# More probability tiles transposed by DMA, another PSUM bank beside PV, and a new order of units at the ends

### What does this kernel compute?

```python
# attention: q, k, v = x @ Wq, x @ Wk, x @ Wv, in blocks of 512 tokens; kc, vc: block before + own block
scores = jnp.einsum('bnqhd,bnkhd->bhnqk', qb, kc) * scale
scores = scores + bias[None, :, None]
scores = jnp.where(mask[None, None], scores, -1e+30)     # 0 <= distance < 512
m = jnp.maximum(scores.max(axis=-1), s)                  # s: the head's sink
p = jnp.exp(scores - m[..., None])
denom = p.sum(axis=-1) + jnp.exp(s - m)
out = jnp.einsum('bhnqk,bnkhd->bnqhd', p, vc) / denom
x = _layernorm(x + out @ Wo)
# FFN: base = x @ weight.T; probs = softmax(x @ router_w.T); the top 2 of 8 experts, of rank 16
expert_out = jnp.einsum('ner,ne,eor->no', Ax, w_dense, lora_B) * SCALING
x = _layernorm(x + base + expert_out)
```

### What was edited?

- Of head 0, all odd steps from 8 to 103 are transposed by DMA, where only those with c = 1 were: 48 tiles for 24. They take their slots in turns of three over two steps each, and the first load of Wo, which lands in those slots, waits for the last of them.
- In turns of the loop in which PV runs, the companion unit uses bank 1 in place of bank 3. The shares of a unit that run ahead of a transposition are changed.
- At the start, the tables of pair 0 stand ahead of the second group of projections, and those have fixed banks and another order.
- At the end of the attention, the four whole output units come first and the four that consist of one matmul after them.
- In the FFN, router, transposes and low-rank matmuls stand at other places between the main matmuls, and half of the second normalisation goes to ScalarE.

```diff
--- before.py
+++ after.py
@@ -470,12 +470,12 @@
 
     def pslot(u, hh):
         if hh == 0 and by_dma(u, 0):
-            return WO0 + 656 * (u // 4 % 3)
+            return WO0 + 656 * (u // 2 % 3)
         return PB[hh][u % PBN[hh]]
 
     def by_dma(u, hh):
         if hh == 0:
-            return steps[u][2] == 1 and 8 <= u < 104
+            return steps[u][2] % 2 == 1 and 8 <= u < 104
         return 4 <= u < 120
 
     slot_user = {}
@@ -698,12 +698,12 @@
     def norm2(t):
         ls = LNS[t]
         rs = ln_scales(t, 5 if t == 7 else 4)
-        spans = (("V", 0, 1024), ("V", 1024, 2048))
+        spans = (("S", 1024, 2048), ("V", 0, 1024))
         if t == 7:
             spans = (("S", 1216, 2048), ("V", 0, 640), ("V", 640, 1216))
-            shift = put("V", lambda v: v.scalar_tensor_tensor(
-                out=f(ls + 68, [1, 1]), in0=f(ls + 60, [1, 1]), scalar=-1.0,
-                in1=f(ls + 64, [1, 1]), op0=ALU.mult, op1=ALU.mult), after=[rs], mark=True)
+        shift = put("V", lambda v: v.scalar_tensor_tensor(
+            out=f(ls + 68, [1, 1]), in0=f(ls + 60, [1, 1]), scalar=-1.0,
+            in1=f(ls + 64, [1, 1]), op0=ALU.mult, op1=ALU.mult), after=[rs], mark=True)
         done = {}
         for eng, c0, c1 in spans:
             src = f(R1[t] + 2 * c0, [1, c1 - c0])
@@ -761,7 +761,10 @@
             yield 0
 
     feed.add(lambda k: in_turn(k_group(0, 0), k_group(1, 0), *(v_single(t) for t in range(4))))
-    feed.add(lambda k: in_turn(k_group(0, 1), q_group(0, 0), k_group(1, 1)))
+    feed.drain()
+    for c in range(2):
+        new_tables(0, c)
+    feed.add(lambda k: in_turn(q_group(0, 0, 5), k_group(0, 1, 6), k_group(1, 1, 0)))
     feed.drain()
 
     EARLY = [(0, 0), (1, 0), (2, 0), (0, 1)]
@@ -794,17 +797,16 @@
             _, pr, n = pending_pv.popleft()
             pv(pr, n)
             if pr == 15 and n == 0:
-                for (t, oc), (t2, oc2) in zip(LATER, EARLY):
+                for t, oc in LATER:
                     wo_unit(t, oc)
-                    wo_unit(t2, oc2, NI - 1, NI)
+                for t, oc in EARLY:
+                    wo_unit(t, oc, NI - 1, NI)
                 for oc in (2, 3):
                     for t in range(4):
                         wo_unit(t, oc)
             return True
 
     U = len(steps) - 2
-    for c in range(2):
-        new_tables(0, c)
     window_work(0)
     feed.begin(0)
     for u in range(0, U + 1, 2):
@@ -832,12 +834,15 @@
                 load_wv(pr // 2 + 2)
             if pr == 13:
                 load_r(0, "G", [wv_done[6]])
-                load_wo(0, [tr_tok[v, 0] for v in (93, 97, 101)], width=512)
+                load_wo(0, [tr_tok[v, 0] for v in (99, 101, 103)], width=512)
         if n == 1 and c == 2:
             if pr + 1 < NPAIR:
                 window_work(pr + 1)
         feed.run()
-        feed.begin(3)
+        if c == 2:
+            pending_pv.append((m + (2 if by_dma(u, 1) else 1), pr, n))
+        with_pv = bool(pending_pv) and m >= pending_pv[0][0]
+        feed.begin(1 if with_pv else 3)
         if n == 0 and c == 0:
             next_tables(pr)
         if n == 1 and pr + 1 < NPAIR:
@@ -845,10 +850,7 @@
         turns = [(w, hh) for w in (u, u + 1) for hh in range(2) if not by_dma(w, hh)]
         if len(turns) == 1:
             normalise(u + 1)
-        share = {1: (1.0,), 2: (0.36, 0.38), 4: (0.25, 0.2, 0.25, 0.2)}[len(turns)]
-        if c == 2:
-            pending_pv.append((m + (2 if by_dma(u, 1) else 1), pr, n))
-        with_pv = bool(pending_pv) and m >= pending_pv[0][0]
+        share = {1: (0.5,), 2: (0.36, 0.33), 4: (0.25, 0.2, 0.25, 0.2)}[len(turns)]
         for w, hh in turns:
             if w == u + 1 and hh == 0:
                 normalise(w)
@@ -909,24 +911,25 @@
         router(t)
     held = [(t, 0) + ffn_main(t, 0) for t in range(2)]
     scx_transpose(0)
-    held += [(t, 0) + ffn_main(t, 0) for t in range(2, 4)]
+    held.append((2, 0) + ffn_main(2, 0))
     scx_transpose(1)
-    for h in held[:2]:
+    held.append((3, 0) + ffn_main(3, 0))
+    ffn_low(*held[0])
+    scx_transpose(2)
+    held.append((0, 1) + ffn_main(0, 1))
+    ffn_low(*held[1])
+    scx_transpose(3)
+    held.append((1, 1) + ffn_main(1, 1))
+    for h in held[2:]:
         ffn_low(*h)
-    held.append((0, 1) + ffn_main(0, 1))
-    scx_transpose(2)
-    ffn_low(*held[2])
-    held.append((1, 1) + ffn_main(1, 1))
-    scx_transpose(3)
-    for h in held[3:]:
-        ffn_low(*h)
+    y_transpose(4, 0)
     rest = [(t, oc) for oc in range(1, 4) for t in range(4)][2:]
     for idx, (t, oc) in enumerate(rest):
         ffn_low(t, oc, *ffn_main(t, oc))
-        if idx < 8:
-            y_transpose(4 + idx // 2, idx % 2)
-        if idx in (2, 4, 6, 8):
-            router(3 + idx // 2)
+        if idx < 7:
+            y_transpose(4 + (idx + 1) // 2, (idx + 1) % 2)
+        if idx in (1, 3, 5, 7):
+            router(4 + idx // 2)
         if idx >= 8:
             scx_transpose(idx - 4)
     for oc in range(2):
```

### What did one profiled run look like?

One profiled execution on the slowest core, in us unless ns is written; L12 is line 12 of the kernel. 1 busy time (PEld: TensorE's weight loads), 2 busy tenths in 40 slices (PEclk: granted clock), 3 DMA queues, 4 the chain that ended last, 5 costly groups with the idle time before them and its releaser, 6 DMA issues.

```text
span 903.1 us, 17596 instructions; the slowest of 8 cores (899.2 to 903.1 us)
## 1 busy us (share of the span) xinstructions
PE 834.0 (92%) x5757; PEld 469.7 (52%) x5757; DVE 508.5 (56%) x1300; ACT 447.4 (50%) x986; POOL 123.4 (14%) x233
## 2 busy tenths in 40 slices
PE   3489999999999999999999999998699999998995
PEld 1245565665655556546556556563344445454443
DVE  1026666666666666665666666666555536546543
ACT  2145666766766667666666675765400432042000
POOL 7001301301211121030130141002000000000000
PEclk9889999999999999999999999999889999999998
DMA  9998978887597694697898769449929485003212
GB/s 124 158 169 132 106 107 121 110 110 121 68 145 104 77 158 88 85 132 89 108 126 97 121 122 176 105 90 157 172 70 210 96 140 94 0 2 140 94 48 93
DMA packets 134730, 100.80 MB, mean 112 GB/s; under 512 B 98896, under 2 KB 122448, under 8 KB 133104
## 3 DMA queue, kind: packets, MB, share of 16 engines
q0 software_dynamic: 32544, 53.52, 41.0%
q1 hardware_dynamic: 102096, 46.15, 29.7%
HBM read 117.53 MB, written 8.49 MB: 140 GB/s over the span
## 4 chain that ended last, share of the span: by engine, by line
PE 81%; issue 5%; ACT 5%; DMA 4%; DVE 4%; POOL 1%; DVEq 0%; ACTq 0%; POOLq 0%
PE psS L379 12%; PE psS L681 9%; PE psP L392 9%; PE psS L410 9%; PE psS L562 9%; PE psP L379 6%; PE psP L410 5%; PE psT L542 5%; PE psT L516 4%; PE psS L447 4%; DMA sb<-xt 4%; ACT sb L492 3%; PE psS L392 3%; PE psP L562 2%; PE psP L681 2%
## 5 line engine op out<-in xcount | busy, mean ns | idle before, releaser
L462 DVE CUSTOM_DVE_ANT_0 sb<-psS,sb 128x640 f32<-128x640 f32 x256 | 218.8, 883 | 165.0 <-PE psS L447 94.1
L492 ACT ACTIVATE sb<-sb 128x641 bf16<-128x641 f32 x256 | 213.2, 833 | 113.7 <-DVE sb L462 106.2
L379 PE MATMUL psS<-sb 128*128 128x512 bf16 x512 | 126.1, 384 | 13.5 <-DMA sb<-xt 7.4
L681 PE MATMUL psS<-sb 128*128 128x512 bf16 (+1 forms) x448 | 99.4, 375 | 0.0
L504 DVE TENSOR_SCALAR sb<-sb 128x640 bf16<-128x640 bf16 x256 | 89.0, 389 | 14.1 <-DVE sb L500 0.5
L532 DVE COPY sb<-psT 128x640 bf16<-128x640 bf16 x108 | 53.1, 492 | 71.6 <-PE psT L516 71.6
L392 PE MATMUL psP<-sb 128*128 128x512 bf16 x384 | 88.7, 382 | 0.0
L562 PE MATMUL psS<-sb 128*128 128x512 bf16 x386 | 86.7, 379 | 0.4 <-DVE sb L462 0.4
L410 PE MATMUL psP<-sb 128*128 128x256 bf16 x736 | 86.6, 273 | 0.0
L410 PE MATMUL psS<-sb 128*128 128x256 bf16 x736 | 85.4, 273 | 1.3 <-DVE sb L462 1.3
L379 PEld LDWEIGHTS psS<-sb 128*128 128x128 bf16 x512 | 47.0, 98 | 67.7 <-issue 24.5
(11 more groups left out here) (111 smaller groups left out, 816.1 us busy)
## 6 DMA issues: line engine op xcount, KB each, us to landing
sb<-gscr SPq DMA_DIRECT2D x32, 320.0 KB, 9.5
sb<-wt POOLq DMA_DIRECT2D x4, 2048.0 KB, 17.0
sb<-wv POOLq DMA_DIRECT2D x56, 128.0 KB, 7.3
sb<-wk POOLq DMA_DIRECT2D x56, 128.0 KB, 9.5
sb<-wq POOLq DMA_DIRECT2D x56, 128.0 KB, 9.0
y<-sb SPq DMA_DIRECT2D x14, 512.0 KB, 3.6
sb<-xt POOLq DMA_DIRECT2D x12, 512.0 KB, 40.3
sb<-wo POOLq DMA_DIRECT2D x12, 512.0 KB, 22.1
```

Source lines behind the costliest of these rows:

```text
L379: tok = put("T", lambda t, i=i: t.matmul(bank_ap(bank, [1, 512]), b(WK[pr % 2] + i * 128, [1, 128]), b(XT[blk] + i * 512, [1, 512]), start ...
L462: tok = put("V", lambda v: v.tensor_tensor_reduce(out=f(SX[hh], [1, 640]), in0=p(psS[hh], T1 if c % 2 else T0, [1, 640]), in1=f(table, [1, ...
L492: e_tok[u, hh] = put("S", lambda s: s.activation(b(pslot(u, hh), [1, 641]), f(SX[hh], [1, 641]), ACT.Exp, bias=f(st + 4 * hh + 2, [1, 1]), ...
L681: put("T", lambda e, i=i: e.matmul(bank_ap(bank, [1, w]), b(AT + i * 1024 + t * 128, [1, 128]), b(WT[oc] + i * 512 + c0, [1, w]), start=(i ...
```

### What were the times without the change?

| | |
|---|---|
| median of 3 runs | 904.26 us (904.13 to 904.28) |
| the profiled execution: its own time / its span | 904.68 us / 903.1 us |
| spans of the 8 cores | 899.2 to 903.1 us |
| PE busy | 834.0 us (92%) |
| DVE busy | 508.5 us (56%) |
| ACT busy | 447.4 us (50%) |
| DMA, share of 16 engines: software queue / hardware queue | 41.0% / 29.7% |
| DMA transposes | 140, 4.4 us from issue to landing (median) |
| loads of wk, 128 KB each | 9.5 us from issue to landing (median) |

### What was expected?

The prediction took TensorE to bound the kernel from 100 to 580 us. Gains of 10.7, 4, 3 and 1 us made 18.7 us; less 2 to 3 us for DMA, it forecast 888 us, range 881 to 897.

### Did it help?

The edit saved 3.2% of the run time.

| | before | after |
|---|---|---|
| median of 4 runs each, us | 904.27 (904.13 to 906.19) | 876.71 (874.17 to 965.02) |
| ratio, with its 95% interval | 1 | 0.968 (0.9653 to 0.9708) |
| the profiled execution: its own time / its span, us | 904.68 / 903.1 | 878.33 / 876.8 |
| spans of the 8 cores, us | 899.2 to 903.1 | 868.7 to 876.8 |

The kernel became 3.2% faster. One die ran disturbed in the run of 965.02 us; here and in all experiments such runs are left out of the ratios and times. The forecast of 888 us, with a range from 881 to 897, had the direction and missed the size: it expected 16 us and 29 came.

What follows compares the result with a forecast made beforehand.

Steps and rivals of the forecast that it cites:

- The unloads that go too were VectorE's and not on the path: Middle of the kernel: the 24 dropped unloads, 0.49 us each, were VectorE's work off the path, so no gain was counted.
- 120 transposes give 10.7 us, 89 ns each: Middle of the kernel: 24 more tiles sent to DMA, five transposes each, free TensorE of 10.7 us.
- The other bank gives 4 us: Blocks with PV: the companion starts in bank 1, free earlier than bank 3; 4 us of 8.2 us of bank waits return.
- 3 us from the last turn of the attention: Around 640 us: a whole group replaces one matmul as filler before normalisation; 3 us of 8.4 us of waits are gained.
- 1 us from start and FFN: Start and FFN: earlier tables and the new order in the FFN may give 1 us together.
- DMA takes back 2 to 3 us: Middle of the kernel: 24 extra DMA transposes raise DMA's busy share to about 0.9, costing 2 to 3 us.
- The way to a slower kernel: Transposes and weight loads crowd each other; late arrivals cost 1.5 us in each of 12 pairs beyond gains, ending at 915 us.

### Why the direction was right and the size wrong

The time came out at 875.3 us, 29 us below 904.3; 16 were forecast and the range ended at 881. The median core gained 31.0 us, where the gains of the forecast add up to 18.7: tile and bank brought 21 us and not 14.7, the end of the attention 5.8 and not 3, start and FFN 4.1 and not 1.

**The main cause: the turns with PV were bound by a chain over three engines, and the change takes it off the path.** A turn is one pass of the main loop, two tiles of 128 queries for two heads. Its chain ran from the bias passes and exponents through normalisation on VectorE, transposition on TensorE and unload on VectorE, through the same three again for a second tile, to PV. In pairs 1 to 12 a turn with PV went from 9.48 and 9.41 us (the two blocks of queries) to 8.60 and 8.54, 0.88 us for each of 24 turns, 21 of the 31 us that the median core gained. With one tile (the one of step c = 3) alone put back on TensorE, and all else as changed, the kernel took 895.9 us and the turn 9.49 us: the whole gain of the middle was gone.

**"The unloads that go too were VectorE's and not on the path": this step failed.** It was read from averages, VectorE busy for 64% and TensorE for 98% of the middle. In the turn with PV each of the two tiles went through normalisation, transposition and unload in a row, on one buffer (`psT`) that PV needs too, and PV started 0.15 us after the end of the last unload. The second tile held 1.79 us of that chain, from one transposition to the next, but 0.28 us of TensorE's work. TensorE had slack in those turns, in waits too short to stand out. So with the old bank the tile alone took the turn from 9.48 to 8.95 us, 12.7 us in 24 turns, of which 6.7 are TensorE's own time.

**"120 transposes give 10.7 us, 89 ns each": mis-sized, and too large.** The 89 ns were busy time over count, in which the end of each group's last matmul (some 0.16 us) is included. From start to start a transpose takes 56 ns and the five of a tile 0.28 us, so all 24 tiles are 6.7 us of TensorE's time. That the term of 10.7 us lies near the 12.7 us of the tile alone is luck. The Trainium skill ("TensorE: Matmul & The Clock Gate", section "Back-to-back issue gap") gives some 56 ns for 128 columns as the isolated gap and some 81 ns as the sustained rate with weight loads; this trace, where each transpose has its weight load, has 56 ns. By 81 ns the 24 tiles would be 9.7 us, an estimate from that page. It would not have helped either: the tile was worth what the turn lost by the chain.

**"The other bank gives 4 us": mis-sized, and its condition was missed.** The companion is the unit of projection work that TensorE does while the probabilities are being normalised. With its old bank (bank 3) put back alone the kernel took 882.1 us: the bank is worth 0.35 us per turn, 8.4 us in 24 turns, beside a tile that goes by DMA. Beside a tile on TensorE it is worth nothing: with that tile back on TensorE and the new bank kept the turn took 9.49 us, and in pairs 13 and 14, where both tiles of such a turn stay on TensorE, it took 9.48 us before and 9.49 after, as the wait for the bank turned into one of 0.37 or 0.26 us for the normalisation. The tally of waits also said too little: a bank wait listed at 0.29 us delays the next matmul by 0.45, since the end of the matmul ahead counts as busy for 0.16 us. The Trainium skill warns of reading headroom off the busy share ("Perfetto Trace Analysis", section "Identifying the Most-Contended Engine": matmul busy share does not tell how near TensorE is to its limit, since matmuls are pipelined). The traces agree: 196.08 of 200 us busy before, in turns of which 0.88 us could go.

**What the prediction did not price: the place of the transposition.** Which share of the companion runs ahead of the transposition was named by no term. With the single tile transposed behind the whole companion the kernel took 891.5 us: PV waits 0.74 us for the unload. The half that now runs behind the tile hides it, and is worth 16 us.

**"3 us from the last turn of the attention": right in mechanism, too small.** With the old order of the output units put back alone the kernel took 881.0 us, 5.7 us more than changed. The forecast took 3 us out of 8.4 us of listed waits for the normalisation. In that one turn, on the slowest core, TensorE waited 3.7 us for all its releasers and waits 0.5 us now, and the matmuls behind it, 16 in 5.46 us at a granted clock of 0.65, take 3.62 us at 1.00: 3.2 and 1.8 us, 5.0 together. The tally of waits for the normalisation hides it: 8.4 us before and 8.8 after, since new ones of 0.37 and 0.26 us stand in pairs 13 and 14, and one in pair 15, now without a wait for the bank ahead of it, grew from 0.52 to 1.12 us.

**"1 us from start and FFN": 4.1 us by the marks** (1.8 ahead of pair 1, 1.8 in the FFN, 0.5 behind it). In the start the first scores waited 0.84 us for a projection's copy out of PSUM, and the first bias pass then came behind seven table copies on ScalarE (1.43 us behind the scores, 0.77 now). Four other kernels with the new start and FFN reached pair 1 at 98.7 to 99.3 us (101.1 before) and went from the router to the FFN's last main matmul in 132.1 to 132.4 us (133.8 before), so these 1.8 us each are no chance of one execution; behind that matmul the same kernels took 10.2 to 11.1 us (10.4 before, 9.9 after), so the last 0.5 us may be. No run put the old order back, so what in these parts brings the gain is argued, not shown.

**"DMA takes back 2 to 3 us": right in size, not in kind.** The median core gained 31.0 us and the time 29.0, so 2.0 us went back. But no turn of pairs 1 to 14 became longer by more than 0.05 us on the median core, though DMA's share of the middle rose to 0.92 and 0.89. What came instead are single transposes too late for PV: core 2 stood 4.3 us in pair 3, and two of its turns were longer by 6.0 us in all. So the slowest core of the profiled execution lies 6.6 us above the median core, where 1.8 us were before. In three other executions the slowest core spanned 872.6 to 874.1 us, 1.5 to 3.6 us above its median core; for these no trace tells the reason.

**The way to a slower kernel did not come, and its price does not add up.** It had tiles or weights late in every pair, 1.5 us in each of 12 beyond what is gained, and named 915 us. Those 18 us above 904.3 are 922 us, and above the forecast of 888 they are 906.

### What carries over to other kernels?

This is what one kernel shows, as advice. Follow one turn of a loop row by row before pricing a change in it: if each step starts within a few tenths of a microsecond of the end of the one ahead, on whatever engine, the turn is as long as that chain, even with the main engine at 98% busy. Then a step taken out of the chain shortens the turn until the engine's own work sets it (here by 0.88 us, with the bank, for a step of 1.79), and a wait that the main engine loses beside the chain is worth nothing by itself. Place the rest of the filler behind the last link that has an unload, and give the last turn of a loop a whole unit of filler too.

### What was not expected of the hardware?

PV was held up by a single late DMA transpose (the timeline of core 2 after: the next seven issues of transposes by SyncE, and the PV that waited):

```profile
174.38 22.17 SPq L510 DMA_TRANSPOSE sb<-sb  x7
...
187.42 2.01 PE L542 MATMUL psT<-sb 128*64 128x512 bf16 x16 [4.34 <-DMA sb<-sb]
```

The transpose that came last before this PV had been issued at 169.38 us and landed at 187.03, 17.7 us later, the longest landing on this core; the median is 4.4 us, and two turns are 17.2 us long. SyncE spent 22.17 us on the seven transposes that it issued next, when one takes it 1.2 us as a rule and up to 8.9 us; DMA's share in the 10 us from 170 on is 1.37, and in the next 10 us 1.20, of what 16 engines can show as busy. In the kernel before no PV waited for a transpose, with landings of up to 18.3 us on the slowest core and 20.9 us on another, and two turns of 18.1 us. Such waits stand in two other cores of the changed kernel (1.1 and 0.5 us), in four with the old output order (0.3 to 2.0 us), in one with bank 3 (1.5 us) and in none of the kernel with the late transposition, which has the same 164 transposes and longer turns. That the shorter turn leaves a slow landing no room fits this; but core 4 of the changed kernel had a landing of 19.3 us without a wait, so the longest landing alone does not tell, and it was not tried by itself. Nor was a kernel with two tiles on TensorE and later transpositions, so whether the old chain could be shortened by placement alone stays open.

The clock granted to TensorE stayed at 1.00 in the middle, for all that TensorE does more per microsecond, but for the place where core 2 stood still: 0.89 from 180 to 190 us, and the 16 matmuls of that PV took 2.01 us for the usual 1.28.
